# Building the count matrix of a graph: TensorE's registers filled for 48 steps at a time instead of 24

### What does this kernel compute?

```python
edge_index = jnp.stack([src, dst])
# layer 0 (twice), and with other weights layer 3
norm = dinv[src] * dinv[dst]                       # dinv = deg ** -0.5
msg = (x @ W)[src] * norm[:, None]
agg = jax.ops.segment_sum(msg, dst, num_segments=3125) + b
# layer 1
red = jax.ops.segment_sum(h[src] + relvectors[edge_rel], dst, num_segments=3125)
# layer 2: attention over the same edges, with edge_attr and edge_weight
x = _layernorm(x + layer(x, ...), axis=-1)         # after each layer
```

### What does the change do?

TensorE's program alone changes. The load of the 24 places of a batch moves out of `batch` to the top of the loop's body, where the places of both batches are loaded one after the other (48 registers); the second batch of a pass then has no load ahead of it. Matmuls, waits and semaphores are the same, in the same order.

```diff
-            def batch(n, slot):
-                _, offsets = nc.values_load_multi_w_load_instructions(
+            def places(n):
+                return nc.values_load_multi_w_load_instructions(
                     keep["offset"][0:1, bass.ds(n * BUILD_BATCH, BUILD_BATCH)], engines=[mybir.EngineType.PE],
                     min_val=0, max_val=2 * REGION_COLS - BUILD_COLS,
-                    skip_runtime_bounds_check_because="the chip counted these places itself")
+                    skip_runtime_bounds_check_because="the chip counted these places itself")[1]
+
+            def batch(n, slot, offsets):
                 pe.wait_ge(cols_hot, n + 1)
                 pe.sem_inc(tick, 1)
                 pe.wait_ge(rows_hot, n + 1)
...
             pe.sem_inc(added, 2)
             with pe.Fori(0, BATCHES // 2) as i:
-                batch(i * 2, 0)
-                batch(i * 2 + 1, 1)
+                offsets = places(i * 2), places(i * 2 + 1)
+                for slot in range(2):
+                    batch(i * 2 + slot, slot, offsets[slot])
```

### What does the profiler show before the change?

How to read it: one execution, slowest core, us unless ns; L and a number is a source line. 1 busy time by engine, 2 the same in 40 slices (tenths; PEclk the granted TensorE clock), 3 DMA queues, 4 the chain that set the end, 5 groups by cost and what they waited for, 6 DMA issues and landing times. The chain is left out here.

```text
span 2506.3 us, 45221 instructions
## 1 busy us (share of the span) xinstructions
PE 1915.6 (76%) x8937; PEld 1146.2 (46%) x8938; DVE 1381.1 (55%) x3750; ACT 935.0 (37%) x2303; POOL 557.0 (22%) x631
## 2 busy tenths in 40 slices
PE   4434666589669749979765999899998889955984
PEld 2223444345435435545433455555555555543543
DVE  7113777620330261017766688888888888855006
ACT  2002666510010000003201677777777787722000
POOL 0000000000000010000011566556565665610001
PEclk7556666699889979989978799989999999977997
DMA  2000000045620241032232566656666666575714
GB/s 83 0 0 4 0 0 0 12 144 181 187 85 20 81 135 41 21 102 86 63 114 95 154 185 177 173 175 175 176 181 182 177 182 182 174 237 163 233 42 148
DMA packets 227812, 286.30 MB, mean 114 GB/s; under 512 B 23848, under 2 KB 192112, under 8 KB 227763
## 3 DMA queue, kind: packets, MB, share of 16 engines
q1 hardware_dynamic: 186499, 147.61, 19.2%
q0 software_dynamic: 41280, 138.31, 18.3%
HBM read 224.80 MB, written 61.02 MB: 114 GB/s over the span
## 5 line engine op out<-in xcount | busy, mean ns | idle before, releaser
L1462 PE MATMUL edge_ps_d<-edge_w,edge_attr 65*128 65x512 f32 x880 | 446.5, 631 | 84.1 <-DMA edge_attr<-attr_t 81.6
L1441 POOL DMA_INDIRECT edge_kv<-kv,edge_src_now x440 | 464.3, 1055 | 201.6 <-issue 105.7
L772 PE MATMUL agg_sums<-first_adj,agg_parts 128*128 x2400 | 415.8, 336 | 67.5 <-DVE agg_parts L726 67.5
L772 PEld LDWEIGHTS agg_sums<-first_adj,agg_parts 128*128 128x128 f16 x2400 | 235.2, 99 | 249.1 <-issue 83.6
L1462 PEld LDWEIGHTS edge_ps_d<-edge_w,edge_attr 65*128 65x128 f32 x880 | 158.4, 198 | 233.3 <-issue 229.9
L1570 DVE SCALAR_TENSOR_TENSOR edge_prod<-edge_ps_q,all_q_scale,edge_kv 128x256 f32<-128x256 f32 x440 | 201.8, 479 | 94.8 <-DMA edge_kv<-kv,edge_src_now 89.3
L1513 ACT ACTIVATE edge_d_kv<-edge_ps_d 128x512 f32<-128x512 f32 x440 | 232.5, 601 | 35.1 <-PE edge_ps_d L1462 34.3
L1488 PE MATMUL edge_ps_m<-edge_message,edge_hot 128*128 128x256 f32 x880 | 219.7, 394 | 4.3 <-DVE edge_message L1583 4.3
L1488 PEld LDWEIGHTS edge_ps_m<-edge_message,edge_hot 128*128 128x128 f32 x880 | 176.2, 200 | 82.6 <-issue 61.9
L586 ACT ACTIVATE first_adj<-build_part 128x1200 f32 x136 | 159.1, 1170 | 117.7 <-PE build_part L618 106.0
L1593 DVE TENSOR_TENSOR edge_total<-edge_total,edge_ps_m 128x256 f32 x440 | 180.9, 411 | 28.5 <-PE edge_ps_m L1488 28.0
(11 more groups left out here) (257 smaller groups left out, 2037.6 us busy)
## 6 DMA issues: line engine op xcount, KB each, us to landing
adj_copy<-first_adj SPq DMA_DIRECT2D x8, 2500.0 KB, 9.9
second_adj<-adj_copy SPq DMA_DIRECT2D x6, 2500.0 KB, 10.0
edge_attr<-attr_t SPq DMA_DIRECT2D x440, 32.5 KB
edge_dst_all<-dst_place SPq DMA_DIRECT2D x110, 128.0 KB
agg_t<-agg_staged SPq DMA_DIRECT2D x64, 200.0 KB, 1.9
agg_raw<-x SPq DMA_DIRECT2D x75, 128.0 KB, 2.1
gcn_agg<-agg_t SPq DMA_DIRECT2D x75, 128.0 KB, 2.1
edge_kv<-kv,edge_src_now POOLq DMA_INDIRECT x440, 4.3
```

What stands on the lines that cost most here:

```text
L772: last = nc.tensor.matmul(ps[:, par, h, 0:CHUNK], parts[:, s, part, h * P:(h + 1) * P], adj[:, s, bass.ds((j * 2 + par) * CHUNK, CHUNK)], ...
L1441: nc.gpsimd.indirect_dma_start(kv[:, k, :], None, io["kv"], bass.IndirectOffsetOnAxis(ap=src_now[:, k:k + 1], axis=0), bounds_check=NODES_ ...
L1462: nc.tensor.matmul(ps_d[:, k % G, :], attr[:, k, :], w[:, :], start=True, stop=True).then_inc(multiplied, 1)
```

### What were the times without the change?

| | us |
|---|---|
| median of 3 runs (lowest to highest) | 2507.55 (2502.72 to 2511.69) |
| the profiled execution | 2508.03 (span in the trace 2506.3) |
| the build loop, first batch to last (L618 starts) | 232.1 to 488.1 |
| in it: L618, one step's matmul, x816 | 143.2 busy, 332 ns each |
| in it: L586, ScalarE's copy, x136 | 159.1 busy, 1170 ns each; idle before it 117.7, of which 106.0 until L618 |
| in it: L519, VectorE's one-hot columns, x34 | 90.4 busy, 2658 ns each |
| in it: L519, VectorE's one-hot rows, x34 | 59.5 busy, 1751 ns each |
| in it: L538, VectorE's addition, x136 | 48.9 busy, 360 ns each |

### Faster or slower?

The kernel now needs 0.67% more time.

| | before | with the change |
|---|---|---|
| median of 5 runs (lowest to highest), us | 2506.99 (2502.72 to 2511.69) | 2524.05 (2516.73 to 2530.98) |
| ratio, 95% interval | | 1.0067 [1.0038, 1.0097] |
| span of the profiled execution, us | 2506.3 | 2529.3 |
| build loop, first group's start to last group's start, us | 231.95 to 487.39: 255.4 | 235.81 to 508.01: 272.2 |

The kernel is slower by 17 us of the medians, and the build loop alone by 16.8 us. The profiled execution of the change is its slowest: its span is 23.0 us longer than the one before, of which 3.9 us lie ahead of the loop's start and some 2.3 behind it. The first load of the loop began 3.7 us later already, so those 3.9 us come from ahead of what was changed. So the loop is what has to be explained.

What follows compares the result with a forecast made beforehand. No engine is full; the build's chain runs through TensorE. A pair: 5.75 + 6.85 + 4.1 + 0.37 = 17.1 us against 15.1 to 15.5, so 17 pairs cost some 28 to 34 us; predicted 2533 us, range 2498 to 2550.

Steps and rivals of the forecast that it cites:

- two loads back to back cost twice one: TensorE's register loads in the build: about 0.085 us a register, small fixed part, so 2.05 us move between batches, none removed.
- the odd batch's delay: Build, odd batch: first addition behind VectorE's columns, 3.75 us after its start instead of 1.9; 1.8 us longer inside.
- the double load: TensorE, ahead of the even batch: loading 48 registers together takes 4.1 us a pair.
- The start of the odd batch: Build loop, TensorE: the odd batch can start about 5.75 us after the even one instead of 7.94.
- The branch: Build loop, TensorE: the loop's branch adds 0.37 us to each pair of batches.
- The other side: Build's loads: second shares first's latency; pair loses up to 2.05 us; time near 2500, at best 2490; faster given 0.2.

### Why the time went up, and which terms of the prediction held

**Loads in a row share nothing.** The prediction said that two loads back to back cost twice one, so that time is moved and not removed. It drew this from four registers that VectorE loads in 0.65 us at most, which would also have allowed a fixed part of 0.37 us (estimate: 0.65 us for 4 registers and 2.05 us for 24 make 0.07 us a register and 0.37 us fixed). That the fixed part is next to nothing was taken and not shown, and to that extent it was luck: it measured 78 ns. The step itself held: 34 loads of 24 registers take 1617 ns each before and after the change. The step from the last group of a pass to the next pass grew from 3.71 to 5.38 us, the step between its two batches fell from 3.31 to 1.55 us; together 7.02 before and 6.93 after.

**The main cause is VectorE's order of work, which was covered by a load ahead of each batch and no longer is in the odd ones.** VectorE makes the next batch's one-hot columns (2.66 us) after a batch's last addition and ahead of the next batch's first one. With a load ahead of every batch TensorE stood still during much of that. With the change the odd batch starts at once, its first addition waits behind the columns, and TensorE's third group waits for that addition: from the second group to the third 2.73 us instead of 1.52. Over the 17 passes that is 20.6 us, all of it in 16 of them: in the last pass, where VectorE makes no next columns, the step was 1.44 us. Some 4 us come back in the fourth group and another 3 us at the starts of the batches; the other steps add some 3.5 us, which makes the 16.8 us of the loop. A pass took 16.32 us instead of 15.25, the loop 272.2 instead of 255.4. With VectorE's columns put behind the first two additions in the odd batches alone, and the loads still together, that step was 1.46 us, the loop 254.3, and the kernel as fast as before (2509.35 against 2510.53 us, ratio 0.9992 [0.9973, 1.0012]). That run shows the cause: it takes away the wait and leaves the loads, and of the pass the steps outside that batch's second to fourth group stayed within 0.04 us.

**The terms that were too large are the odd batch's delay and the double load.** The prediction added up a pass of 17.1 us; it was 16.32.
- The start of the odd batch, 5.75 us after the even one: measured 5.77 (1.20 + 1.64 + 1.38 + 1.55). Right. Without the change it was 7.47 us, though, and not the 7.94 us that the prediction gave: 7.94 is the time from an odd batch's last group to the last group of the even batch behind it.
- The odd batch was to take 1.8 us longer inside, since its first addition would come 3.75 us after its start instead of 1.9. From its first group to its fourth it took 5.17 us instead of 4.07, so 1.10 longer. The columns began only 0.67 to 1.03 us after the odd batch, and the first addition followed 3.25 to 3.61 us after its start; the step from the third group to the fourth then gave back 0.25 us. This is the larger miss.
- The double load: 4.1 us, from 0.085 us a register. Measured 1617 ns a load, 3.42 us from the start of the first to the end of the second. The price had been read off a gap between matmuls, which holds waits and the hand-over as well, though the load has rows of its own. In the gap itself the second load added 1.67 us (5.38 less 3.71), where 2.05 was put down.
- The branch, 0.37 us: before the change the step between batches that holds the loop's branch was 0.40 us longer than the one without it (3.71 against 3.31). That agrees, though no run here takes the branch alone away.

In the prediction's sum the odd batch, the double load and the branch made 11.32 us; from the odd batch's start to the next pass it measured 10.55.

**The sum gave 28 to 34 us of loss and the forecast 26; it came out at 17 us.** The direction and the range held. The misses are of size and in the same direction: a pass took 1.07 us more than before, where the prediction had 1.6 to 2.0.

**The other side, that the second load shares the first one's latency and the time ends near 2500 us, is refuted.** With 12 registers a batch instead of 24 (half the places left out) the load took 848 ns instead of 1617, and two loads in a row took 1617 ns each. Its evidence was the gap of 2.76 us for 11 registers in the stage before. That gap is real, but its cause is another: those loads take 1317 to 2661 ns, a matter of how many registers and from where (below), not of a latency that the next load would share.

**What nobody should conclude: that making the columns behind the first two additions is better in itself.** On the kernel before, with a load ahead of every batch, the same order made the kernel slower, 2532.25 us (ratio 1.0112 [1.0065, 1.0159]): columns and rows then stood ahead of the odd batch's last additions, and the even batch's third group came 2.80 us after its second instead of 1.60. What had been expected of it was no change.

### What carries over to other kernels?

An idle stretch of one engine may be the cover for another's work: before a fixed cost is gathered in one place, look at what the other engines do during each of its pieces, and move their order with it. Gathering pays only where a piece has a fixed part to save; measure a load of registers by its own rows under the engine's sequencer, not by the gap around it. In this kernel loads of 4, 12 and 24 registers from places that are multiples of four were the cheap ones (67 to 84 ns a register), and 11 registers from other places took 239 ns each: it is worth trying such counts and places first.

### What did the runs show of the hardware?

The time of a load of registers from on-chip memory depends on count and place, as the loads of these runs show. Source line of the load in the stage before (11 registers), and of the edges' stage (4 registers), both in the kernel before:

```profile
L423 PEldq TENSOR_LOAD <-prep_places_i x40: 1317/2633/2661, 34.8 to 202.0; - x40
```

```profile
L1449 PEldq TENSOR_LOAD <-edges_places x110: 330/334/352, 1380.1 to 2188.3; - x110
```

| registers | place of the first in its table | ns | estimate: 78 + 64 for each in a full four, 245 for each other one |
|---|---|---|---|
| 4 | multiple of 4 | 334 | 334 |
| 12 | multiple of 4 | 848 | 846 |
| 24 | multiple of 4 | 1617 | 1614 |
| 6 | multiple of 4 | 820 | 334 + 2 x 245 = 824 |
| 6 | 2 more than a multiple of 4 | 1468 | 6 x 245 = 1470 |
| 11 | multiple of 4 | 1317 to 1328, the first of all 1530 | 590 + 3 x 245 = 1325 |
| 11 | not a multiple of 4 | 2633 | 11 x 245 = 2695 |

The estimate's numbers come from three rows (12 and 24 registers, and 6 from a place that is no multiple of four); the other four rows it meets within 3%, that first load of 1530 ns apart. The pattern fits reads of four registers at a time where the place allows, and of one at a time, each some 250 ns, where it doesn't. The split by place is worked out from the kernel's slices and the order of the durations: six places a group start at 0, 6, 12, 18, and every second load is the short one; eleven places start at 0, 11, 22, 33, and of the 40 loads exactly the 1st, 5th, 9th and so on are short. No run shifts the table alone, and the short loads are also always the same calls of the loop's body, so the reading in fours is argued, while the durations are measured. The Trainium skill, page "Runtime: NRT & Kernel Launch", section on instruction fetch mechanics, says of register loads from HBM that they cost some 200 ns a register even in bulk. Here, from SBUF, 64 ns a register was measured for whole fours and about 245 ns outside them; no run here loads registers from HBM.

That is why six places ahead of each group made the kernel take 2598.01 us where the same 24 in one load take 2510.53: 2 x 820 + 2 x 1468 = 4576 ns a batch instead of 1617, in 34 batches 101 us more, of which the loop shows 92.
